# A four-layer graph network on one core: who spreads the one-hots of the cells, and in what order the setup runs

## The diff under test

In the cells' stage the compare that makes `from_dst` moves from GpSimd to VectorE, one step ahead of its use, and `to_src` is laid out with the cells innermost and compared with a copy of the column numbers in that layout. In the setup, ScalarE issues the loads of the edge arrays, of the ranks' inputs and of the source indices at the start, the raw arrays in pieces of 112 partitions and the rest; the edge table is laid out before the ranks; the 49 gathers are issued by GpSimd inside the ranks' block, whose two subtractions go to VectorE; the node product comes before that block and its store is issued in it.

```diff
+def load_edge_arrays(act, g, edges):
...
+    act.wait_ge(g.raw_padded, 3)
+    for key in ("dst", "src", "len"):
+        for a, b in ((0, 112), (112, full)):
+            act.dma_start(edges[key][a:b, :], of[key][a * L:b * L].rearrange("(p n) -> p n", n=L)).then_inc(g.raw_in, 16)
+        act.dma_start(edges[key][full:full + 1, 0:E - full * L], of[key][full * L:E].unsqueeze(0)).then_inc(g.raw_in, 16)
+    act.dma_start(edges["win_raw"][:], ins["dst"].rearrange("(s n) -> s n", n=P * K)).then_inc(g.win_in, 16)
+    act.dma_start(edges["win_time"][:], ins["edge_weight"].rearrange("(s n) -> s n", n=P * K)).then_inc(g.win_in, 16)
+    act.dma_start(edges["dst_i"][:], ins["dst"].rearrange("(s p k) -> p s k", p=P, k=K)).then_inc(g.win_in, 16)
+    act.dma_start(g.t["src_i"][:, 0:g.S, :], ins["src"].rearrange("(s p k) -> p s k", p=P, k=K)).then_inc(g.src_in, 16)
@@ load_and_lay_out @@
         @block.scalar
         def _(act):
+            load_edge_arrays(act, g, edges)
             act.wait_ge(squared, 1)
             act.activation(norms[:], norms[:], ACT.Sqrt, scale=float(C)).then_inc(rooted, 1)
         @block.vector
         def _(dve):
             link = Chain(dve, chain)
+            pad_edge_arrays(dve, g, edges)
             dve.wait_ge(pool_ready, 5)
@@ windows @@
         @block.sync
         def _(sp):
-            sp.dma_start(raw[:], ins["dst"].rearrange("(s n) -> s n", n=L)).then_inc(loaded, 16)
...
+            for a, z in ((0, 112), (112, P)):
+                sp.dma_start(g.xa.rearrange("(p j) c -> p j c", p=P)[a:z], edges["xa"][a:z, :, :]).then_inc(g.xa_stored, 16)
             sp.wait_ge(ready, 1)
...
         @block.gpsimd
         def _(pool):
             pool.iota(iota_i[:], pattern=[[1, R]], base=0, channel_multiplier=0).then_inc(pool_done, 1)
-            for j in range(2):
-                pool.wait_ge(rounded, j + 1)
-                pool.tensor_tensor(x, x, parts_of(j), ALU.subtract).then_inc(taken, 1)
+            for w in range(NW):
+                pool.sem_inc(tick, 1)
+                pool.indirect_dma_start(out=edges["got"][:, w, :], out_offset=None, in_=g.edge_rows[:, :],
+                                        in_offset=bass.IndirectOffsetOnAxis(ap=edges["row_i"][:, w:w + 1], axis=0))\
+                    .then_inc(g.rows_gathered, 16)
...
@@ attend_by_cells @@
-        to_src = [sb(f"to_src{b}", [SLOTS, CELLS, C], BF16) for b in two]
+        to_src = [sb(f"to_src{b}", [SLOTS, C, CELLS], BF16) for b in two]
+        source_of = sb("source_of", [SLOTS, C, CELLS], BF16)
...
-                    ins_ = pe.matmul(tally_ps[:, at * D:(at + 1) * D], to_src[r][:, i, :], to_dst[r][:, i, :], start=True, stop=True)
+                    ins_ = pe.matmul(tally_ps[:, at * D:(at + 1) * D], to_src[r][:, :, i], to_dst[r][:, i, :], start=True, stop=True)
...
-                act.copy(to_src_f[r][:, 0:len(cells(c)), :], to_src[r][:, 0:len(cells(c)), 0:P]).then_inc(to_src_out, 1)
+                act.copy(to_src_f[r][:, 0:len(cells(c)), :], to_src[r][:, 0:P, 0:len(cells(c))].rearrange("p c k -> p k c")).then_inc(to_src_out, 1)
...
+            def spread_dst(j, b, c):
+                dve.wait_ge(ids_in[half_of(c)], 32 * j + 32)
+                if j > 1:
+                    dve.wait_ge(v_ready, (j - 2) * NC + (c + 1))
+                dve.tensor_scalar(from_dst[b][:, span(c)], dst_row[:, span(c)], t["half1"][:, 0:1], None,
+                                  ALU.is_equal).then_inc(dst_ready, 1)
...
-                dve.tensor_tensor(to_src[r][:, 0:m, :], rows(t["count_b"][:], m), bcast(at(0), C), ALU.is_equal)
+                dve.tensor_tensor(to_src[r][:, :, 0:m], source_of[:, :, 0:m], rows(at(0), C), ALU.is_equal)
...
+                    if c is not None:
+                        if c + 1 < NC:
+                            spread_dst(j, b, c + 1)
+                        elif has(j + 1):
+                            spread_dst(j + 1, 1 - b, 0)
                     if late:
                         weigh(*late)
...
-                if not isinstance(j, int) or j > 1:
-                    pool.wait_ge(v_ready, (j - 2) * NC + (c + 1))
-                pool.sem_inc(pool_tick, 1)
-                pool.tensor_scalar(from_dst[b][:, span(c)], dst_row[:, span(c)], t["half1"][:, 0:1], None,
-                                  ALU.is_equal).then_inc(dst_ready, 1)
@@ first_layer @@
-    with ExitStack() as ph:
-        xa = sb(ph, "xa_sb", [P, NB, C])
-        node_linear(g, "xa", x, [(t["Wn1_node"], t["L0_gnn_bn1"], xa)])
-        to_table(g, [(g.xa, xa)])
-    g.clear_semaphores()
     fast_l0(g)
@@ gnn @@
+                with ExitStack() as early:
+                    load_and_lay_out(g, ctx, room)
+                    split_weights(g)
+                    g.clear_semaphores()
+                    list_rows(g)
+                    node_linear(g, "xa", g.t["x_sb"], [(g.t["Wn1_node"], g.t["L0_gnn_bn1"], g.edges["xa"])])
+                    g.clear_semaphores()
+                    windows(g)
+                    g.clear_semaphores()
+                    fields_of_rows(g)
                 first_layer(g, first)
```

More of the change, by code:

```diff
@@ L92, in _, with room_for_edges @@
                     pool.sem_clear(s)
-def load_and_lay_out(g, ctx):
+def room_for_edges(g, keep, early):
+    nc, NB, NW, S, E, t = g.nc, g.NB, g.NW, g.S, g.E, g.t
+    KR = EDGE_ROW
+    RB = -(-E // (SLOTS * KR))
+    g.row_blocks, g.row_run = RB, RB * KR
+    sem = lambda name: g.forever.enter_context(nc.semaphore(name))
+    kept = lambda name, shape, dt=F32: keep.enter_context(g.sbuf(name, shape, dt))
+    sb = lambda name, shape, dt=F32: early.enter_context(g.sbuf(name, shape, dt))
+    g.rows_gathered, g.raw_padded, g.raw_in = sem("rows_gathered"), sem("raw_padded"), sem("raw_in")
+    g.win_in, g.src_in, g.xa_stored = sem("win_in"), sem("src_in"), sem("xa_table_stored")
+    t["src_i"], t["zeros"] = kept("src_i", [P, S + 1, K], I32), kept("zeros", [P, 26 * W])
+    t["rank_f"], t["first4"] = kept("rank_f", [P, S, K]), kept("first4", [P, S * K, 4], BF16)
+    t["iota_r"] = kept("iota_r", [P, R])
+    t["slot_len"] = kept("slot_len", [SLOTS, 3, NB, NW], BF16)
+    t["pay"], t["group"] = kept("pay", [SLOTS, NW, KR, FIELDS], BF16), kept("group", [SLOTS, NW, KR], BF16)
+    edges = {key: sb(key + "_raw", [SLOTS, g.row_run], F32 if key == "len" else I32) for key in ("src", "dst", "len")}
+    edges["win_raw"], edges["win_time"] = sb("win_raw", [S, P * K], I32), sb("win_time", [S, P * K])
+    edges["dst_i"] = sb("dst_i", [P, S, K], I32)
+    edges["row_i"], edges["base"] = sb("row_i", [SLOTS, NW], I32), sb("base", [SLOTS, NW])
+    edges["got"] = sb("edges_got", [SLOTS, NW, 3 * KR])
+    edges["xa"] = sb("xa_sb", [P, NB, C])
+    g.edges = edges
+    return edges
@@ new lines, in pad_edge_arrays @@
+def pad_edge_arrays(dve, g, edges):
+    last = slice(SLOTS - 32, SLOTS)
+    dve.memset(edges["src"][last, :], 0).then_inc(g.raw_padded, 1)
+    dve.memset(edges["dst"][last, :], 1 << 20).then_inc(g.raw_padded, 1)
+    dve.memset(edges["len"][last, :], 0.0).then_inc(g.raw_padded, 1)
+    dve.memset(g.t["src_i"][:, g.S, :], 0)
+def load_edge_arrays(act, g, edges):
+    ins, E, L = g.ins, g.E, g.row_run
+    full = E // L
+    of = {"src": ins["src"], "dst": ins["dst"], "len": ins["edge_weight1"].rearrange("n o -> (n o)")}
+    act.wait_ge(g.raw_padded, 3)
[7 more added lines that the diff above has]
+    act.dma_start(g.t["src_i"][:, 0:g.S, :], ins["src"].rearrange("(s p k) -> p s k", p=P, k=K)).then_inc(g.src_in, 16)
@@ L97, in load_and_lay_out @@
+def load_and_lay_out(g, ctx, room):
     nc, ins, NB, S, N, NW = g.nc, g.ins, g.NB, g.S, g.N, g.NW
@@ L102, in sb @@
         return t
-    tensors = {}
+    tensors = t = {}
     g.t = tensors
@@ L137, in load_and_lay_out @@
     sb("value_scale", [C, 1])
+    edges = room()
     with ExitStack() as ph:
@@ L181, in _ @@
             pool.iota(count_i[:], pattern=[[1, C]], base=1, channel_multiplier=0).then_inc(pool_ready, 1)
+            pool.memset(t["zeros"][:], 0.0).then_inc(pool_step, 1)
+            pool.wait_ge(pool_step, 5)
         @block.tensor
@@ L1202, in general_gnn, with room_for_weights @@
         general_layers(g)
-def split_weights(g, ctx):
+def room_for_weights(g, ctx):
     nc, t = g.nc, g.t
@@ L1216, in split_weights @@
     be3_dram = dram("be3_dram", (3, H))
+    g.weight_drams = wt9_dram, we9_dram, be3_dram
+def split_weights(g):
+    nc, t = g.nc, g.t
+    wt9_dram, we9_dram, be3_dram = g.weight_drams
     with ExitStack() as ph:
@@ L1262, in _, with windows @@
             sp.wait_ge(consts_in, 3 * 16)
-def windows(g, ctx):
-    nc, S, ins, t = g.nc, g.S, g.ins, g.t
+def windows(g):
+    nc, S, NW, t = g.nc, g.S, g.NW, g.t
     L = P * K
[L1272 to L1275, removed]
+    edges = g.edges
     dram = lambda name, shape, dt=F32: nc.dram_tensor(name, shape, dt, kind="Internal").ap()
@@ L1281, in windows @@
         sb = lambda name, shape, dt=F32: ph.enter_context(g.sbuf(name, shape, dt))
```

(102 more changed lines are left out.)

## The computation

```python
x = _layernorm(x + L0(x, edge_index, edge_attr_64, edge_weight, ...))   # edge MLP, gate, gather x[row], segment_sum over col
x = _layernorm(x + L1(x, edge_attr_3, edge_weight1, ...))
x = _layernorm(x + L2(x, edge_index, ...))                              # mean of neighbours, two linears
x = _layernorm(x + L3(x, edge_index, ...))                              # GCN convolution, mish

def L1(x, edge_vec, edge_length, ...):                                  # attention over edges, 8 heads
    q, k, v = x @ Wq.T + bq, x @ Wk.T + bk, x @ Wv.T + bv
    attn = einsum('ehd,ehd->eh', q[row], k[col]) / sqrt(16)
    attn = (attn + silu(edge_length @ We1.T + be1) @ We2.T + be2) * cut(edge_length)
    attn = exp(attn - max(attn)); attn = attn / (segment_sum(attn, row)[row] + 1e-8)
    out = segment_sum(attn[:, :, None] * v[col], row) @ Wo.T + bo
    return norm(x + out)
```

## The kernel as it stood

| what | us |
|---|---|
| median of 3 runs | 3513.57 |
| the profiled execution, its own time | 3504.72 |
| its span in the trace | 3503.0 |
| weights loaded and turned | 0 to 41 |
| weights split into parts | 41 to 55 |
| ranks (`windows`) | 55 to 131.9 |
| source indices (`load_edges`) | 131.9 to 144.6 |
| edge table and gathers (`rows_of_windows`) | 144.6 to 294.7 |
| node product and its store | 294.7 to 322.5 |
| layer 0 | 322.5 to about 1850 |
| cells of layer 1 | about 1960 to 3060 |
| busy over the span: PE, DVE, ACT, POOL | 2664.7, 2157.7, 1408.6, 2210.7 |

### One profiled run, no edit

The page is one execution under the profiler, slowest core; times in us unless marked ns, Lnnn a source line. Parts: engine busy times, 40 slices in busy tenths (PEclk is TensorE's granted clock), DMA queues, the critical chain, the costliest instruction groups (busy, mean ns, idle before and its releaser), DMA issues. The chain is left out here.

```text
span 3503.0 us, 62998 instructions
## 1 busy us (share of the span) xinstructions
PE 2664.7 (76%) x19436; PEld 1945.0 (56%) x19436; DVE 2157.7 (62%) x4031; ACT 1408.6 (40%) x2839; POOL 2210.7 (63%) x1928
## 2 busy tenths in 40 slices
PE   0002999999999999999524999999999999836490
PEld 0001555555555555555323888888888888723450
DVE  2213566666666666663361688888888888872507
ACT  1001444444444444444221565666565565520100
POOL 1041888888878878877304899999898898700000
PEclk9997899999999999988665799999999999978795
DMA  2211222222222222222104222222222221106060
GB/s 49 53 34 54 64 65 63 63 63 61 63 63 63 63 62 63 63 62 62 42 9 125 86 95 76 87 95 96 96 96 80 96 93 68 67 10 230 0 230 19
DMA packets 185462, 256.63 MB, mean 73 GB/s; under 512 B 93833, under 2 KB 148266, under 8 KB 184092
## 3 DMA queue, kind: packets, MB, share of 16 engines
q1 hardware_dynamic: 113292, 196.98, 16.9%
q0 software_dynamic: 71968, 57.04, 7.4%
HBM read 217.35 MB, written 35.66 MB: 72 GB/s over the span
## 5 line engine op out<-in xcount | busy, mean ns | idle before, releaser
L1973 POOL DMA_INDIRECT xa_got<-xa_table,xa_slot x825 | 1011.9, 1226 | 330.2 <-issue 206.7
L2433 POOL TENSOR_SCALAR from_src<-src_row,part 125x512 bf16<-125x512 bf16 (+1 forms) x325 | 484.8, 1492 | 201.1 <-DMA dst_row<-cell_rows 168.9
L2438 POOL TENSOR_SCALAR from_dst<-dst_row,half 128x512 bf16<-128x512 bf16 (+1 forms) x325 | 509.2, 1567 | 0.0
L2224 PE MATMUL sum_bank<-msg,to_src_f 128*125 128x136 f32 x2450 | 385.0, 301 | 0.0
L2275 ACT COPY q_cell<-q_ps 128x512 f32<-128x512 f32 (+1 forms) x325 | 182.5, 561 | 469.7 <-PE q_ps L2174 469.5
L2329 DVE TENSOR_TENSOR prod<-k_ps,q_cell 128x512 f32<-128x512 f32 (+1 forms) x325 | 213.9, 658 | 240.2 <-PE k_ps L2184 128.5
L2195 PE MATMUL bias_ps<-L_gnn_We_T,hid 128*128 128x8 f32 x2450 | 344.0, 266 | 0.0
L2195 PEld LDWEIGHTS bias_ps<-L_gnn_We_T,hid 128*128 128x128 f32 x2450 | 330.1, 209 | 12.2 <-issue 12.1
L1808 ACT ACTIVATE msg<-xa_got 125x384 f32<-125x384 f32 x275 | 143.7, 523 | 461.7 <-DVE xa_got L1902 461.7
L2224 PEld LDWEIGHTS sum_bank<-msg,to_src_f 128*125 128x125 f32 x2450 | 326.2, 199 | 0.0
L1896 DVE SCALAR_TENSOR_TENSOR efT<-ef_ps,L_gnn_be,gateT 128x375 f32<-128x375 f32 x275 | 166.3, 605 | 257.4 <-PE ef_ps L1711 257.3
(11 more groups left out here) (359 smaller groups left out, 4811.6 us busy)
## 6 DMA issues: line engine op xcount, KB each, us to landing
counts_in<-counts_dram SPq DMA_DIRECT2D x50, 784.0 KB, 4.7
ea<-in_edge_attr_dram SPq DMA_DIRECT2D x275, 93.8 KB
src_row<-cell_rows SPq DMA_DIRECT2D x25, 896.0 KB, 5.0
dst_row<-cell_rows SPq DMA_DIRECT2D x25, 896.0 KB, 6.8
counts_dram<-tally SPq DMA_DIRECT2D x25, 784.0 KB, 3.4
src_row<-cell_rows SPq DMA_DIRECT2D x25, 672.0 KB, 4.1
dst_row<-cell_rows SPq DMA_DIRECT2D x25, 672.0 KB, 5.5
xa_got<-xa_table,xa_slot POOLq DMA_INDIRECT x825, 3.3
```

The costliest lines, as they stand in the source:

```text
L1973: pool.indirect_dma_start(out=xa[:, k, :], out_offset=None, in_=g.xa[:, :], in_offset=bass.IndirectOffsetOnAxis(ap=xa_slot[:, k:k + 1], ax ...
L2224: ins_ = pe.matmul(sum_ps, to_src_f[r][:, i, :], msg[r][:, i, :], start=(v == 0), stop=(v == NW - 1))
L2433: pool.tensor_scalar(from_src[(b + c) % 2][:, 0:wide(c)], src_row[0:P, span(c)], t["part1"][0:P, 0:1], None, ALU.is_equal).then_inc(src_re ...
L2438: pool.tensor_scalar(from_dst[b][:, span(c)], dst_row[:, span(c)], t["half1"][:, 0:1], None, ALU.is_equal).then_inc(dst_ready, 1)
```

## Forecast, written ahead of the run

Setup was taken as a chain of non-overlapping blocks and the cells' stage as limited by PE, busy 671 of 700 us. The sum was 3514 - 138 (setup) - 30 (cells), about 3346 us, range 3290 to 3400.

## On the chip

Change in run time: -3.8%.

| what | us |
|---|---|
| changed kernel, median of 4 runs | 3382.76 (3370.86 to 3390.87) |
| kernel before, on the same chips, median of 4 | 3515.94 (3508.4 to 3520.78) |
| ratio | 0.962, 95% interval 0.9582 to 0.9659 |
| the profiled execution, its own time and its span | 3389.32 and 3387.6 |

A forecast was written before the change was run, and what follows sets the result against it.

The forecast's parts named there:

- The setup, forecast 138 us less: Before layer 0: 50 + 16 + 13 + 12 + 57 = 148 us off the chain of blocks, less 10, about 138 us.
- the waits for the raw arrays: In the setup: the idle wait for the three raw edge arrays before `base`, 50.8 us, leaves the chain; counted as 50.
- the loads of the ranks: In the setup: the loads at the head of the ranks' stage leave the chain, about 16 us.
- the block of the source indices: In the setup: the block for the source indices leaves the chain, about 13 us.
- the store of the node product: In the setup: the store of `xa`, most of 15.1 us of idle, leaves the chain; counted as 12 us.
- The 10 us taken off for a late layout block: In the setup: ScalarE issues thirteen loads ahead of the square root, which may hold the layout block up; 10 us lost.
- The overlap of the 49 gathers with the ranks: In the setup: 61 us of gathers run beside the ranks' stage of about 57 us; 57 saved, 4 left over.
- So relieving GpSimd frees nothing by itself: In the cells' stage: PE never waits for GpSimd but for VectorE's `to_dst`, 26 us, so lighter GpSimd alone gains nothing.
- VectorE's load stays about level, but the one-hots that PE waits for come sooner: In the cells' stage: new compare 0.2 to 0.36 us, `to_src` about half of 0.72 us; 30 us gained.
- The bound on the stage: In the cells' stage: PE can gain at most its idle time, 29 us in 700, 45 over 1,100 us.
- The way to slower: In the cells' stage: VectorE pays 1.66 us for `from_dst`, 294 us more, about 3670 us; chance of slower 0.02.

## Looking back

### Why the prediction came near the time and missed in the cells' stage

The forecast was 3346 us with a range of 3290 to 3400; 3382.76 us were measured. Of 168 us forecast, 133 came. The main cause of the outcome is the setup: with the new setup and the old cells' stage the kernel took 3373 us, 140 us under the 3514 us of before (ratio 0.961, 0.958 to 0.963), and the whole change took 3383 (0.962, 0.958 to 0.966).

**The setup, forecast 138 us less: right in sum, wrong in two of its terms.** Layer 0 began 130.6 us earlier in the trace. The forecast took the waits for the raw arrays (50), the loads of the ranks (16), the block of the source indices (13) and the store of the node product (12) off the chain, 91 us. By the timelines these four gave 53 (edge table and row list, 63.5 to 10.3 us), 22 (ranks' block, 76.9 to 54.5 us), 13 and 15 us, 103 in all; with 37 for the gathers and 9.4 off, that is the 131 measured. The 10 us taken off for a late layout block were 9.4, but only half of them for the reason given: ScalarE was held by one load's issue for 36 us and VectorE waited 5.1 us for its square root; the other 4.4 are the weights, whose loads, now beside the early ones, let PE start at 39.2 us instead of 34.8. The overlap of the 49 gathers with the ranks was taken as nearly perfect, 57 us, and gave 37: with the gathers in a block of their own, layer 0 began 37.8 us later, 1.2 of it already lost before the ranks, and the kernel took 34 us more. (The 57 us were said to be the length of the ranks' block without its loads; 76.9 less 16 is 61, and it took 54.5.) Side by side, the gathers stretched from 61 to 74 us, single ones from 0.94 to 4.5 us while VectorE scanned, and a barrier waited for the last of them. The term of the overlap is the one that was mis-sized, by 20 us; that the other four gave 12 us more than forecast was luck, and brought the sum near.

**"So relieving GpSimd frees nothing by itself": right.** PE had no wait for GpSimd in the trace of the kernel before, although GpSimd was busy 633 of 700 us. With `from_dst` kept on GpSimd and only the new layout of `to_src`, GpSimd was busy 643 of 700 us and the kernel took 3331 us, less than any other that does all the work.

**"VectorE's load stays about level, but the one-hots that PE waits for come sooner", worth 30 us: this is the step that failed.** The two edits of VectorE's work pull against each other, by 36 to 51 us each:

| with the new setup | `from_dst` on GpSimd | on VectorE |
|---|---|---|
| `to_src` in the old layout | 3373 us | 3419 us |
| `to_src` with the cells innermost | 3331 us | 3383 us |

The new layout brings 42 us (36 with the compare on VectorE), the move costs 45 us (51 with the new layout). The sizes were read too kindly: the new compare was put at 0.2 to 0.36 us and took 0.46, `to_src` was put at half of 0.72 us and took 0.51, so VectorE's busy time rose from 589 to 611 of 700 us. And its place was not counted: the code puts the compare between the product of q and k and the weighing of the messages, and everything behind it in the step, the one-hots of the next step among it, comes that much later. So PE's wait for `to_dst`, the one-hot that its tallies need, stayed at 28 us in 700 (26 before). With the compare moved ahead of the product, the work and the engines unchanged, the kernel took 3346 us instead of 3383: the place chosen went with a loss of 36 us. A part of that is the compare itself, which ran in 0.41 us ahead of the product and in 0.47 behind it, and a part goes with the granted clock: in the two traces PE's idle time in the stage differs by 17.6 us, and its busy time with the same matmuls by 15.5 us, at a clock of 0.94 and 0.93. The parts were not separated.

**The bound on the stage, at most 45 us by PE's idle time: it held.** With the new setup and the old cells' stage the kernel took 3373 us and the stage 1195 us. Against that, the new layout of `to_src` alone took 42 us off the kernel and 30 off the stage, and leaving the `to_src` compare out altogether took off 41 and 45 us, with PE at 690 of 700 us. The bound had been scaled from 700 us to 1,100; over the whole stage, 1202 us long, PE was idle for 58 us, and 54 of them were the wait for `to_dst`. The two kernels came out at 3331 and 3332 us, with VectorE at 576 and 553 of 700 us; the second has the shorter stage (1150 us against 1165), and a layer 0 that took 12 us more in its trace, so whether the further relief of VectorE brings anything is not clear. That PE's own stream is the floor then is read from its busy time; no run lightened PE.

**The way to slower** (VectorE paying GpSimd's 1.66 us for the compare) did not come about: 0.46 us.

### What to carry to other kernels

That an engine is busy 90% of the time doesn't make it the one to relieve: look for the wait before the instructions of the engine that never rests, and price every edit by what it does to the engine named there. When work moves to an engine with a fixed order of operations, try it where that engine waits: the kernel with the same compare behind the product was 51 us slower than with the compare on GpSimd, and with it ahead of the product 15 us slower. Two edits that ship together should be timed apart once: here one hid 42 us of gain under the other's 51 us of loss.

### What the runs showed of the hardware

- Loads to 127 partitions moved 24 GB/s with a DMA share of 0.06, one engine of sixteen; cut at partition 112, with the other loads beside them, the stretch moved 130 GB/s.
- VectorE and GpSimd slow one another in both directions. VectorE's compare of 55 x 1874 float32 elements took 6.4 us beside a GpSimd subtraction and 2.1 us without it, its scan 6.6 and 4.1 us; single gathers of GpSimd took up to 4.5 us beside the scan, where alone they took 0.94; `from_src` had a mean of 1.56 us when VectorE had no `from_dst` and 1.69 to 1.71 us when it had (1.61 us with `from_dst` but without the `to_src` compare). Which instruction met which was not varied by itself. This agrees with the Trainium skill, page "GPSIMD Engine Reference", section "8. Key points", by which GpSimd shares its SBUF interfaces with VectorE and contends with instructions in a two-port mode or with two inputs from SBUF.
- Giving both bfloat16 operands of a tensor-tensor compare adjacent elements took 512 elements from 0.72 to 0.41 us at best (0.51 in the mean); `to_dst`, still with a broadcast operand innermost, needs 0.42 us for 256. The last step of a group, with one cell of 128 elements, went the other way, from 0.27 to 0.42 us. The Trainium skill, page "VectorE: DVE Perf Modes", section "Mode 2×_1P — pack two bf16 into one 32-bit read", gives two elements a cycle for 16-bit operands of step one; the rows agree in direction, with a ratio of 1.8 at best and 1.4 in the mean.
- The tensor-scalar compare of 512 bfloat16 elements took anything from 0.35 to 0.69 us in the steps shown; its mean was 0.41 us ahead of the product and 0.47 us behind it. In the step where it took 0.69 us GpSimd ran `from_src` for most of it (the compare from 2408.93 to 2409.62 us, `from_src` from 2407.81 to 2409.47); in the one where it took 0.35 us GpSimd ran only a copy of 0.29 us.
- PE's weight loads from the strided `to_src` took 118 ns instead of 98 in the median, and ScalarE's widening copy 0.64 instead of 0.60 us, so reading the interleaved layout cost little.
